# Four-block row loads in the first graph layer, and the experts' second bias added by VectorE

## The edit

In the first layer a row load brings four blocks (512 KB) into one of three buffers instead of one block into one of four, and is issued two groups ahead of its use. In the second layer the one-row bias matmul is gone; the biases lie broadcast over the partitions, and VectorE adds them as it moves the result out of PSUM, in place of ScalarE's copy. To make room, the rings of tokens have 192 instead of 256 columns (ROOM 128 instead of 192), and the scratch for DMA descriptors is half as large.

```diff
-TB = 4
+TB = 3
+AHEAD = 2
-WIN, ROOM, RING = 64, 192, 256
+WIN, ROOM, RING = 64, 128, 192
+QUAD_AT = [BLOCK_AT[c * HB + b] for c in range(PH * PIECES) for b in range(0, HB, BLOCKS)]
+QUADS = len(QUAD_AT)
...
-    rows_in = [x2, free, hS2[:, 0:D], hS2[:, D:2 * D]]
+    rows_in = [new[:, (3 + u * BLOCKS) * D:(3 + (u + 1) * BLOCKS) * D].rearrange("p (r n) -> p r n", r=BLOCKS) for u in range(TB)]
...
-        def load_rows(j):
-            wait(sp, s_block, j - TB + 1)
-            b = j % NB
-            sp.dma_start(rows_in[j % TB], ytab[0][b * P:(b + 1) * P, :]).then_inc(s_rowsin[j % TB], 16)
+        def load_rows(u):
+            b, n = u // CHUNKS % PIECES * HB + u % CHUNKS * BLOCKS, blocks_of(u)
+            if u >= TB:
+                sp.wait_ge(s_block, blocks_through(u - TB))
+            sp.dma_start(rows_in[u % TB][:, 0:n, :], ytab[0][b * P:(b + n) * P, :].rearrange("(r p) d -> p r d", p=P))\
+                .then_inc(s_rowsin[u % TB], 16)
...
-                for j, n in enumerate(BLOCK_AT):
+                for u, n in enumerate(QUAD_AT):
+                    if CUM[k] <= n - AHEAD < CUM[k + 1]:
+                        load_rows(u)
+                for u, n in enumerate(QUAD_AT):
                     if CUM[k] <= n < CUM[k + 1]:
-                        load_rows(j)
-                        if j % HB % BLOCKS == 0:
-                            store_mat(j)
+                        store_mat(u)
...
         act.wait_ge(s_y2C, NS1)
+        for e in range(NEXP):
+            act.dma_start(b2_s[e], eb2[e:e + 1, :].broadcast_to([P, D])).then_inc(s_b2, 16)
...
-        def result2(n):
-            act.wait_ge(m_y, n + 1)
-            stored(act, n - 1)
-            act.activation(ysb[n % 2], psY[n % 2][:, 0:D], ACT.Copy).then_inc(m_yC, 1)
...
             for n in tiles[0:2]:
-                result2(n)
                 move_up(n)
...
-            pe.matmul(psY[n % 2][:, 0:D], ones[at_p:at_p + 1, :], b2_r[at_p:at_p + 1, at_c:at_c + D], start=True, stop=False)
             for m in range(KD):
-                t = pe.matmul(psY[n % 2][:, 0:D], hidS[n % 2][:, m, :], w2_s[:, e, m, :], start=False, stop=(m == KD - 1))
+                t = pe.matmul(psY[n % 2][:, 0:D], hidS[n % 2][:, m, :], w2_s[:, e, m, :], start=(m == 0), stop=(m == KD - 1))
...
+        def result2(n):
+            v.wait_ge(m_y, n + 1)
+            stored(v, n - 1)
+            v.tensor_tensor(ysb[n % 2], psY[n % 2][:, 0:D], b2_s[TILES2[n]], ALU.add).then_inc(m_yC, 1)
+
+        v.wait_ge(s_b2, NEXP * 16)
...
             turn2(2)
+            for n in tiles[0:2]:
+                result2(n)
             if s:
                 router2(s)
             turn2(3)
             if s:
                 weights2(s)
+            for n in tiles[2:]:
+                result2(n)
+            if s:
                 places2(s)
                 counts2(s)
...
-    nc = bacc.Bacc("TRN2", target_bir_lowering=False, num_devices=1, dynamic_dma_scratch_size=4096)
+    nc = bacc.Bacc("TRN2", target_bir_lowering=False, num_devices=1, dynamic_dma_scratch_size=2048)
```

More of the change, by code:

```diff
@@ L221, in build @@
     hS2 = work[:, 8 * D:10 * D]
-    rows_in = [x2, free, hS2[:, 0:D], hS2[:, D:2 * D]]
     low_t, key_t = work[:, 5 * D:5 * D + ND], [work[:, 8 * D - ND:8 * D], past]
     assert 2 * ND <= 3 * D
-    assert len(rows_in) == TB
     at2[0] = 0
@@ L282, in build @@
     b1_s = sb("b1_s", [P, NEXP, KD])
-    b2_s = [old[:, (11 + e) * D:(12 + e) * D] for e in range(NEXP)]
+    b2_last = sb("b2_last", [P, 2 * D])
+    b2_s = [*(old[:, (12 + e) * D:(13 + e) * D] for e in range(4)), *(new[:, (1 + e) * D:(2 + e) * D] for e in range(2)),
+            *(b2_last[:, e * D:(e + 1) * D] for e in range(2))]
     xS = [sb(f"xS{u}", [P, D]) for u in range(2)]
@@ L287, in build @@
     unread = [t.rearrange("p (k n) -> p k n", k=KD) for t in (xS[1][:, :], b2_s[-1][:, :])]
-    ring = old[:, 0:16 * D].rearrange("p (e k c) -> p e k c", e=NEXP, k=KD)
+    ring = old[:, 0:12 * D].rearrange("p (e k c) -> p e k c", e=NEXP, k=KD)
     agg2 = old[:, 16 * D:17 * D].rearrange("p (k n) -> p k n", k=KD)
@@ L293, in build @@
     before, ones = new[:, 0:P], new[:, P:2 * P]
-    b2_r = new[:, D:3 * D]
     hidS = [new[:, (3 + u) * D:(4 + u) * D].rearrange("p (k n) -> p k n", k=KD) for u in range(2)]
@@ L553, in landed2, with quad_of, blocks_of, blocks_through @@
         r = j % 2
-        return 16 * (len(range(r, BLOCKS1, TB)) + 2 * (j // 2 + 1))
+        return 16 * (len(range(r, QUADS, TB)) + 2 * (j // 2 + 1))
+    def quad_of(j):
+        return j // HB * CHUNKS + j % HB // BLOCKS
+    def blocks_of(u):
+        return min(BLOCKS, HB - u % CHUNKS * BLOCKS)
+    def blocks_through(u):
+        return u // CHUNKS * HB + min(HB, (u % CHUNKS + 1) * BLOCKS)
     def uses(k):
@@ L626, in both, with store_mat @@
             store_out(s)
-        def load_rows(j):
-            wait(sp, s_block, j - TB + 1)
-            b = j % NB
-            sp.dma_start(rows_in[j % TB], ytab[0][b * P:(b + 1) * P, :]).then_inc(s_rowsin[j % TB], 16)
-        def store_mat(j):
-            p, c, b = j // (PIECES * HB), j // HB % PIECES, j % HB
-            n = min(BLOCKS, HB - b)
+        def load_rows(u):
[4 more added lines that the diff above has]
+                .then_inc(s_rowsin[u % TB], 16)
+        def store_mat(u):
+            p, c, b, n = u // (PIECES * CHUNKS), u // CHUNKS % PIECES, u % CHUNKS * BLOCKS, blocks_of(u)
             if b == 0:
-                sp.wait_ge(s_mat, sum(place <= BLOCK_AT[j] for place in TILE_AT))
+                sp.wait_ge(s_mat, sum(place <= QUAD_AT[u] for place in TILE_AT))
             to = amat[p // 2, c * HB + b:c * HB + b + n, :, p % 2 * DW:(p % 2 + 1) * DW].rearrange("b p d -> p b d")
@@ L963, in _ @@
                 act.dma_start(w2_s, ew2.rearrange("e (k p) n -> p e k n", p=P)).then_inc(s_experts, 16)
-                for e in range(NEXP):
-                    at_p, at_c = e % 4 * 32, e // 4 * D
-                    act.dma_start(b2_r[at_p:at_p + 1, at_c:at_c + D], eb2[e:e + 1, :]).then_inc(s_experts, 16)
             if s:
@@ L1049, in _ @@
         with act.If(general2(act) > 0):
-            for e in range(NEXP):
-                act.dma_start(b2_s[e], eb2[e:e + 1, :].broadcast_to([P, D])).then_inc(s_b2, 16)
             act.sem_inc(s_rC, 1)
@@ L1318, in dense @@
                 pe.wait_ge(s_mat, sum(place <= BLOCK_AT[j] for place in TILE_AT))
-            pe.wait_ge(s_rowsin[j % TB], (j // TB + 1) * 16)
+            u = quad_of(j)
+            rows = rows_in[u % TB][:, b % BLOCKS, :]
+            pe.wait_ge(s_rowsin[u % TB], (u // TB + 1) * 16)
             for k in range(KD):
-                m = pe.matmul(psY[k][:, 0:DW], rows_in[j % TB][:, k * P:(k + 1) * P], mat[:, b * DW:(b + 1) * DW],
+                m = pe.matmul(psY[k][:, 0:DW], rows[:, k * P:(k + 1) * P], mat[:, b * DW:(b + 1) * DW],
                               start=b == 0, stop=b == HB - 1)
@@ L1427, in _ @@
         pe.wait_ge(s_const, 5)
-        pe.wait_ge(s_experts, 32 + NEXP * 16)
+        pe.wait_ge(s_experts, 32)
         for i in range(NI + 2):
@@ L1490, in _ @@
         v.memset(xS[0][:, :], 0.0).then_inc(s_pads, 1)
-        link(v.memset(work[:, 5 * D:8 * D], 0.0))
+        link(v.memset(work, 0.0))
         link(v.memset(resb, 0.0))
@@ L2085, in dense_sums2 @@
             v.sem_inc(s_dense, 1)
-        for i in range(NI + 1):
-            s = i if i else None
+        def result2(n):
[3 more added lines that the diff above has]
+        v.wait_ge(s_b2, NEXP * 16)
+        for i in range(NI + 2):
+            s, last = i if 0 < i <= NI else None, i - 1
+            tiles = range(TAT[last - 1], TAT[last]) if last > 0 else []
             per = PER2[i] if i < NI else 0
@@ L2119, in _ @@
                 weights2(s)
+            for n in tiles[2:]:
+                result2(n)
+            if s:
                 places2(s)
                 counts2(s)
-        for c in range(NI + 1 - BEHIND, NI + 1):
+        for c in range(NI + 2 - BEHIND, NI + 1):
             sum2(c)
@@ L2141, in _ @@
             v.wait_ge(s_dtab, 32)
-            v.wait_ge(s_b2, NEXP * 16)
             further(1)
```

## The computation

```python
def _gcn_conv(x, src, dst, ew, W, b, n_nodes):
    xW = x @ W
    deg = segment_sum(ew, dst) + 1.0
    norm = rsqrt(deg)[src] * ew * rsqrt(deg)[dst]
    agg = segment_sum(norm[:, None] * xW[src], dst)
    return agg + (1 / deg)[:, None] * xW + b

h1 = relu(_gcn_conv(_layernorm(x), src, dst, ew, W1, b1, n))
x = x + relu(_gcn_conv(h1, src, dst, ew, W2, b2, n))

tokens = _layernorm(x)
probs = softmax(tokens @ router_w.T)            # 8 experts, the top 2 are taken and renormalized
out = tokens
for e in range(8):
    h = gelu(tokens @ w1[e] + b1[e])
    out = out + combine[:, e:e + 1] * (h @ w2[e] + b2[e])
x = x + out
```

## Baseline

| | before |
|---|---|
| median of 3 runs | 4135.73 us (4120.77 to 4141.99) |
| the profiled execution: time, span | 4139.56 us, 4137.7 us |
| TensorE matmuls busy | 3474.9 us, 84% |
| TensorE weight loads busy | 2983.4 us, 72% |
| VectorE busy | 2408.6 us, 58% |
| ScalarE busy | 828.9 us, 20% |
| GpSimd busy | 2718.4 us, 66% |
| mean granted TensorE clock | 0.876 |
| chain that ended last, by engine | PE 41%, DVE 17%, POOL 15%, issue 11%, DMA 10% |

### Its profile

How to read it: one execution, slowest core, us unless ns; L and a number is a source line. 1 busy time by engine, 2 the same in 40 slices (tenths; PEclk the granted TensorE clock), 3 DMA queues, 4 the chain that set the end, 5 groups by cost and what they waited for, 6 DMA issues and landing times.

```text
span 4137.7 us, 69393 instructions
## 1 busy us (share of the span) xinstructions
PE 3474.9 (84%) x21075; PEld 2983.4 (72%) x21076; DVE 2408.6 (58%) x9512; ACT 828.9 (20%) x2926; POOL 2718.4 (66%) x2860
## 2 busy tenths in 40 slices
PE   6868878877778787877799999998999989988985
PEld 6656676766666676776688787777777877877774
DVE  6768828854647456333466666666656665565652
ACT  4400000000000000000132232232223222222221
POOL 3167757775757677677666666666666677777761
PEclk9879989998989899876798898999888898898886
DMA  6355565565565554653455555555445455554441
GB/s 157 101 128 149 150 205 149 149 183 161 172 181 166 170 167 137 192 153 112 119 152 150 150 156 155 153 153 155 139 140 146 140 164 153 158 151 132 133 121 52
DMA packets 437633, 615.68 MB, mean 149 GB/s; under 512 B 72707, under 2 KB 346614, under 8 KB 437257
## 3 DMA queue, kind: packets, MB, share of 16 engines
q0 software_dynamic: 134208, 366.66, 31.7%
q1 hardware_dynamic: 295870, 239.48, 18.7%
q10 hardware_dynamic: 7178, 5.02, 0.5%
HBM read 482.98 MB, written 127.89 MB: 148 GB/s over the span
## 4 chain that ended last, share of the span: by engine, by line
PE 41%; DVE 17%; POOL 15%; issue 11%; DMA 10%; ACT 2%; SPq 2%; DVEq 2%; ACTq 0%; POOLq 0%
POOL msg L768 14%; PE part L1254 10%; PE psY L1407 7%; DMA old<-ytab 6%; PE psY L1405 4%; PE psD L1396 3%; PE psY L1321 3%; PE psY L1313 3%; DVE sel L1724 3%; PE psG L1204 2%; PE psD L1254 2%; PE psT L1417 2%; DVE wbuf L1931 2%; DMA msg<-ytab,srcT 1%; DVEq L497 1%
## 5 line engine op out<-in xcount | busy, mean ns | idle before, releaser
L768 POOL DMA_INDIRECT msg<-ytab,srcT x2600 | 2480.9, 954 | 1178.6 <-issue 745.9
L1254 PE MATMUL part<-sel,msg 128*128 128x96 f32 x7808 | 1076.9, 297 | 100.5 <-DMA msg<-ytab,srcT 100.3
L1254 PEld LDWEIGHTS part<-sel,msg 128*128 128x128 f32 x7808 | 1044.5, 214 | 115.7 <-DMA msg<-ytab,srcT 74.4
L1724 DVE TENSOR_SCALAR sel<-iota,relT,ewT 128x96 f32<-128x96 f32 x2600 | 703.9, 350 | 1.9 <-ACT accbuf L879 1.2
L1733 DVE TENSOR_TENSOR accbuf<-accbuf,part 128x192 f32 x488 | 171.7, 352 | 573.4 <-PE part L1254 508.3
L1313 PE MATMUL psY<-wbuf 128*128 128x196 f32 x1072 | 290.7, 375 | 119.1 <-DVE wbuf L1931 79.9
L1254 PE MATMUL psD<-sel,msg 128*128 128x96 f32 x2592 | 346.3, 292 | 36.1 <-DMA msg<-ytab,srcT 35.9
L1254 PEld LDWEIGHTS psD<-sel,msg 128*128 128x128 f32 x2592 | 338.7, 209 | 43.0 <-DMA msg<-ytab,srcT 41.2
L1407 PE MATMUL psY<-wbuf,new 128*128 128x256 f32 x1080 | 363.2, 466 | 0.0
L1313 PEld LDWEIGHTS psY<-wbuf 128*128 128x128 f32 x1072 | 167.7, 194 | 209.5 <-DVE wbuf L1925 169.1
L1321 PE MATMUL psY<-wbuf,old 128*128 128x128 f32 x1176 | 205.2, 328 | 127.6 <-DMA old<-ytab 127.0
(11 more groups left out here) (285 smaller groups left out, 4053.5 us busy)
## 6 DMA issues: line engine op xcount, KB each, us to landing
msg<-ytab,srcT POOLq DMA_INDIRECT x2600
old<-ytab SPq DMA_DIRECT2D x294, 128.0 KB
ytile<-new SPq DMA_DIRECT2D x270, 128.0 KB
ytile<-gb SPq DMA_DIRECT2D x66, 512.0 KB
new<-ytab SPq DMA_DIRECT2D x196, 128.0 KB
amat<-wbuf SPq DMA_DIRECT2D x72, 256.0 KB
ytab<-xS SPq DMA_DIRECT2D x99, 128.0 KB, 2.0
ytab<-msg SPq DMA_DIRECT2D x98, 128.0 KB, 1.8
```

The costliest lines, as they stand in the source:

```text
L768: pool.indirect_dma_start(msg[:, r * GT + j, :], None, ytab[q >= NG1], bass.IndirectOffsetOnAxis(ap=srcT[:, g * GT + j:g * GT + j + 1].bit ...
L1254: m = pe.matmul(slot[:, h * W:(h + 1) * W], msg[:, tile0 + j, h * P:(h + 1) * P], sel[:, sel0 + j, :], start=(j == 0), stop=(j == GT - 1))
L1724: t = v.tensor_scalar(sel[:, r * GT + j, :], iota[:, 0:W], relT[:, g * GT + j:g * GT + j + 1], ewT[:, g * GT + j:g * GT + j + 1], ALU.is_e ...
```

## A guess before measuring

In the second layer TensorE was taken to bind first, then GpSimd once the one-row matmul is gone. About 90 us there plus 45 us from row loads gave 4136 - 135 = about 4000 us, range 3900 to 4085.

## Measured

Change in run time: +216.0%.

| | before | after |
|---|---|---|
| median | 4133.45 us (4120.77 to 4141.99, 4 runs) | 13,058.65 us (13,053.36 to 13,069.55, 4 runs) |
| ratio of after to before | 1 | 3.1604 (95% interval 3.1518 to 3.169) |
| profiled span | 4137.7 us | 13,067.8 us |
| instructions | 69,393 | 150,270 |
| mean granted TensorE clock | 0.876 | 0.685 |

A forecast was written before the change was run, and what follows sets the result against it.

The forecast's parts named there:

- the smaller ring: Final check: waiting tokens may pass 128 where 192 was allowed, so the general path redoes layer 2; strongest way to slower.
- the likeliest case: Whole kernel: faster, at 4000 us, chance 0.80; within half a per cent 0.07, slower 0.13.
- Neither shows in the trace: Said of both feared ways to slower: the smaller ring and the halved descriptor scratch.
- Over 6000 us: Whole kernel's time if the smaller ring makes the general path do layer 2 again.
- Two terms of the sum: Second layer about 90 us, first layer's row loads 45 us; 135 us off 4136 us.
- The cap: Second layer: GpSimd binds, going from 87% to 90 to 92%; about 90 us kept of 170 to 213.
- The 90%: GpSimd's share of the first-layer stretch, 90 to 92%, taken as near its limit in both layers.
- The first layer's gain: Four-block row loads issued two groups earlier: only 45 us counted, with GpSimd at 90%.
- The 127 us: First layer: TensorE's wait before the row blocks' matmuls, 127.0 us, most of which the new row loads should remove.
- The one-row matmul: Second layer, 270 expert tiles: 0.62 us in the chain of waits beside the product's 1.06; 212.8 us of TensorE in sum.
- VectorE's addition: Second layer: replaces ScalarE's 0.39 us copy, about 105 us more for VectorE, counted at little where it would wait anyway.
- The halved descriptor scratch: Gathers: a milder way to slower; 0.1 us more per gather would cost 260 us and end near 4260 us.

## Review

### Why the prediction was wrong

**The main cause.** The forecast was 4000 us, and the kernel took 13,058.65 us, because the smaller ring made the final comparison of the waiting tokens fail: the largest count is 137, the limit fell from 192 to 128, and the general path then computed the second layer anew for 9230 us. With the limit at 137 in the changed kernel it took 3838.81 us, with 136 it took 13,032.29 us, and the kernel before with the smaller ring alone took 13,299.48 us.

**The step that failed.** It was the choice of the likeliest case. The argument went by what the trace shows, found the smaller ring and its outcome ("the general path does layer 2 again and the time is over 6000 us"), and passed over it with "Neither shows in the trace", leaving 0.13 for all that is slower. That a trace says nothing about a limit is no reason to hold that it is kept. Here the mean alone was a warning: 128 tokens with two experts each give 32 tokens per expert and step, and a visit comes every third step, so 96 of 128 places are taken on average before any imbalance. With the largest share, 0.285, it is 109, and one step in 98 above 128 is enough. "Over 6000 us" was also low, since it priced the general path like a second layer of the fast path; it took 9230 us, nearly five times the 1962 us of that layer: 5925 us for its 392 groups, which wait for one another and take 15.1 us each, 2992 us for every token through all eight experts, and 312 us to bring the node table back. The average is not all of it either: the count of 137 came from an expert with a share of only 0.244, which at the end of the schedule waits four steps instead of three.

**Two terms of the sum were too small.** Even without the general path the forecast would have missed: the changed kernel with the limit at 137 took 3838.81 us, 306 us less than the kernel before beside it, where the sum counted 135 us and the range went no lower than 3900 us.

**The second layer's gain was put at half.** The forecast let TensorE lose its 212.8 us of one-row matmuls, but capped the gain at about 90 us, since GpSimd would bind at 90 to 92% of the stretch, the share that it had in the first layer. With the bias on VectorE and the old row loads (limit 137) the kernel took 174 us less (4144.43 to 3970.51 us). The cap was the mis-sized term: with the limit at 137 GpSimd went to 397 gathers in 500 us of that layer, each 0.956 us plus 772.0 / 2600 = 0.297 us of issue, which is 497 us or 99%. The 90% was not GpSimd's limit but its own waiting for TensorE. The kernel before, at the gather's line, idle time by releaser (us, times):

```profile
  PE part L1254: 231.5, 105
...
  PE psD L1254: 45.5, 28
```

and the changed kernel with the limit at 137, from its list of GpSimd's waits (us, times, longest):

```profile
POOL msg L784 <- PE part L1260: 13.6, 40, 1.8
POOL msg L784 <- PE psD L1260: 5.5, 18, 0.3
```

277 us of waiting for a free buffer became 19 us. A gather waits until TensorE has used up the buffer it writes, so an engine that is late in bursts holds up one that is "10% idle". In the second layer these waits were 136 us, with another 45 us in which GpSimd waited until an expert's result was stored; with the bias on VectorE and the old row loads the two came to 11 us, and the 170 us between them are nearly the whole gain of 174 us.

**The first layer's gain was put at a third.** The row loads alone gave 130 us (4144.43 to 4014.0 us), where the forecast counted 45 us, for the same reason: it held GpSimd at 90%, and it went from 364 to 398 gathers in the stretch of 1000 to 1500 us. GpSimd's waits for a free buffer in this layer fell from 141 to 18 us. The 127 us that TensorE waited for row blocks did vanish, as forecast.

**What held.** The one-row matmul lay on the path (8.0% of the chain of waits from 2000 to 3740 us), and the bias part paid. VectorE's addition (0.42 us a tile, 114 us in all; the forecast took 105 us) cost little: VectorE rose from 61% busy (1166.6 of 1900 us) to 71% (1178.9 of 1650 us with the limit at 137) in the second layer, and the stretch still ran at GpSimd's pace. The halved descriptor scratch, feared for 0.1 us more per gather, shows no such price: a gather took 954 ns before and 956 ns in the changed kernel with the limit at 137, and the issue after it 0.305 us each time in both (745.9 us in 2448 times, 772.0 us in 2534). No run changed the scratch alone.

### What to carry to other kernels

When a change makes room by lowering a capacity that depends on data, work out the largest use from the inputs before anything else: a mean of 96 against 128 left a peak of 137, at an irregular end of the schedule, and one constant decided between 3838.81 and 13,058.65 us. Look also at what such a comparison reads and when. Here the count is taken after a step's tokens are added and before the visit takes 128 away; by the code only the count before the addition has to fit ROOM, because another 64 columns lie behind it, and counted from the inputs that is at most 100 (a comparison moved there was not run). And an engine with gaps is not at its limit: add its busy time and issue, see what its remaining waits are released by, and if the change shortens that releaser, let it go to 99% in the forecast, as GpSimd did here.

### What the runs showed of the hardware

A matmul that contracts over one row is no cheaper than a full one. With 256 columns its records took 477 ns on average, and those of the 128-row product beside it 466 ns:

```profile
L1407 PE MATMUL psY<-wbuf,new 128*128 128x256 f32 x1080 | 363.2, 466 | 0.0
```

The Trainium skill says the same on its page "TensorE: Matmul & The Clock Gate", section "Why this matters for your kernels", for a contraction over 32 rows against 128; this trace agrees for one row.

Other products became faster along with the change, in large part because fewer of them ran at TensorE's lower clock. The product with the second weights had a median of 379 ns in both kernels, but a mean of 466 ns before and 411 ns after: 238 of its 1080 records fell into stretches at the lower clock before, 114 after, and there their median was 634 ns. The product with row blocks went from 328 to 279 ns when its waits were gone, with 322 and 16 of its 1176 records at the lower clock. In the stretch of 2500 to 3000 us the granted clock was 0.90 before, 0.95 in the changed kernel, 0.97 with the bias part alone and 0.88 with the row loads alone. In the general path, where TensorE was busy 1452 of 5925 us, it was 0.50, which is the lower level of 1.2 GHz, and the sums of one group took 3.71 us, where one at the full clock in the kernel before (2515.70 us) took 1.76 us.

GpSimd's floor became visible: with nothing to wait for it issues a gather of 128 rows every 0.956 + 0.297 = 1.25 us. With the limit at 137 the 2796 gathers of both layers need 3502 of the 3613 us from the first gather to the last store, so beyond about 110 us any further gain in the two layers has to come from fewer gathers or cheaper ones.
